# The queue orders of the score loop and the tail set out piece by piece in tables

**Profiler page.** One profiled execution on the slowest core, in us unless ns is written; L12 is line 12 of the kernel. 1 busy time (PEld: TensorE's weight loads), 2 busy tenths in 40 slices (PEclk: granted clock), 3 DMA queues, 4 the chain that ended last, 5 costly groups with the idle time before them and its releaser, 6 DMA issues.

```text
span 261.2 us, 4318 instructions; the slowest of 8 cores (257.8 to 261.2 us)
## 1 busy us (share of the span) xinstructions
PE 240.6 (92%) x1699; PEld 131.5 (50%) x1699; DVE 161.5 (62%) x263; ACT 123.5 (47%) x246; POOL 107.5 (41%) x68
## 2 busy tenths in 40 slices
...
GB/s 167 224 324 297 193 322 250 152 261 278 4 4 33 3 0 0 3 141 331 326 67 3 0 0 4 0 3 1 0 3 0 0 3 0 0 3 0 0 1 40
DMA packets 8379, 22.43 MB, mean 86 GB/s; under 512 B 2384, under 2 KB 3928, under 8 KB 7720
## 3 DMA queue, kind: packets, MB, share of 16 engines
...
## 4 chain that ended last, share of the span: by engine, by line
PE 80%; DVE 7%; DMA 5%; ACT 4%; issue 1%; SPq 1%; DVEq 0%
PE v_bank L1519 13%; PE s_bank L1498 9%; PE s_bank L1504 8%; DMA shared<-in_qk 5%; PE m_bank L1472 4%; PE v_bank L1533 4%; DVE maxes L1040 4%; PE m_bank L1785 3%; PE m_bank L1450 2%; PE w_bank L1564 2%; PE m_bank L1374 1%; PE m_bank L1689 1%; PE w_bank L1553 1%; PE m_bank L1360 1%; PE w_bank L1397 1%; PE w_bank L1710 1%
## 5 line engine op out<-in xcount | busy, mean ns | idle before, releaser
L1040 DVE TENSOR_REDUCE maxes<-m_bank 128x1 f32<-128x801 f32 (+1 forms) x64 | 60.4, 982 | 25.3 <-PE m_bank L1472 22.0
L707 POOL TENSOR_TENSOR shared<-shared 128x1024 f32<-128x1024 f32 x24 | 57.1, 2379 | 26.9 <-ACT shared L842 24.2
L842 ACT ACTIVATE shared<-s_bank 128x512 f32<-128x512 f32 (+1 forms) x78 | 44.0, 596 | 39.5 <-PE s_bank L1504 39.1
L1498 PE MATMUL s_bank<-q_both,keys 128*64 128x512 f16 x208 | 40.6, 386 | 0.8 <-ACT shared L844 0.5
L1519 PE MATMUL v_bank<-shared,kv_area 128*64 128x512 f32 (+1 forms) x156 | 40.8, 601 | 0.0
L1504 PE MATMUL s_bank<-q_shift,keys 65*64 65x512 f16 x208 | 40.0, 380 | 0.0
L717 POOL TENSOR_TENSOR x_res<-x_res,turned_area 128x256 f32<-128x256 f32 x4 | 3.8, 952 | 80.2 <-DVE queries_area L210 80.2
L1498 PEld LDWEIGHTS s_bank<-q_both,keys 128*64 128x64 f16 x208 | 11.7, 108 | 24.2 <-ACT shared L842 9.5
L1092 DVE TENSOR_TENSOR shared<-shared 128x512 f32<-128x512 f32 (+1 forms) x24 | 16.5, 689 | 6.2 <-ACT shared L844 5.2
L1504 PEld LDWEIGHTS s_bank<-q_shift,keys 65*64 65x64 f16 x208 | 11.8, 109 | 15.3 <-issue 11.3
L844 ACT ACTIVATE shared<-s_bank 128x512 f32<-128x512 f32 (+1 forms) x26 | 15.2, 596 | 6.6 <-PE s_bank L1504 6.5
...
## 6 DMA issues: line engine op xcount, KB each, us to landing
...
```

Source lines behind the costliest of these rows:

```text
L707: pool.tensor_tensor(sums[b % 2][:, :, :], before[:, :, :], probs[k % RING][:, :, :], ALU.add).then_inc(sum_added[b % 2], 1)
L842: act.activation(probs[k % RING][0:rows(t), half, :], s_bank[u % 2][0:rows(t), :], ACT.Exp).then_inc(exp_done, 1)
L1040: dve.tensor_reduce(maxes[:, g, part:part + 1], m_bank[k][:, 0:end - first], AX.X, ALU.max).then_inc(max_taken, 1)
L1498: pe.matmul(part, k_both[b][:, keys_at], unit_queries(q_both, b, u), start=True, stop=False)
```

**Starting point.**

| | us |
|---|---|
| median of 3 runs | 262.34 (262.03 to 262.73) |
| the profiled execution's own time | 263.01 |
| span of its slowest core (core 1; cores 257.8 to 261.2) | 261.2 |
| busy on that core: TensorE, VectorE, ScalarE, GpSimd | 240.6, 161.5, 123.5, 107.5 |
| TensorE's share of the chain that ended last | 80% |
| setup, loop, tail in the span (read from the chain) | 0 to 54, 54 to 187, 187 to 261 |

**Computes.**

```python
x = x + _L0_xattn_ref(_layernorm(x), ctx_512, ...)   # 16 heads, softmax over 1601 rows of rotated context
x = x + _L0_attn_ref(_layernorm(x), ...)             # self attention over 64 tokens, one head
x = x + _L0_ffn_ref(_layernorm(x), ...)              # gelu, top 4 of 16 blocks kept
x = x + _L1_xattn_ref(_layernorm(x), ctx_512[:, :64], ...)   # 16 heads, causal
x = x + _L1_attn_ref(_layernorm(x), ...)             # one shared key and value head
x = x + _L1_ffn_ref(_layernorm(x), ...)              # top 2 of 8 experts

# inside _L0_xattn_ref
scores = jnp.einsum('bhsr,bhlr->bhsl', q_r, k_r)
attn = jax.nn.softmax(scores, axis=-1)
ctx_c = jnp.einsum('bhsl,bld->bhsd', attn, kv_rope)
```

**Modification.** The order of pieces becomes four sets of tables, one for each engine: what stands behind unit u of batch b (PE_BEHIND, ACT_BEHIND), one list for VectorE and one for GpSimd, and separate lists for the tails of TensorE and ScalarE. Some pieces are split, so that their parts can stand apart: norm into statistics and rows (VectorE), lin_products into halves, hide into router, marks and hide (TensorE), marks and hide (ScalarE), mix into invert_sum and mix, gating into gating and gate_shares, mask into single quarters. Every instruction that computes is kept, with its shape; context gets one more wait.

```diff
-VALUES_U = {7: (0,), 8: (1,), 10: (2,), 11: (3,), 13: (4,), 14: (5,), 16: (6,), 17: (7,), 19: (8,), 21: (9,), 23: (10,), 25: (11,)}
-LAST_VALUES_U = 1
-HOLD_U = 5
-SUMS_U = 9
-OUT_U = 23
-SHIFT_U = 24
-KEY_HIGH_U, KEY_LOW_MAX = 5, 6
-TURN_U = (18, 21)
-
-LAST_BATCH_U, LAST_HOLD_U = 1, (2, 15)
-LAST_LAG = 2
-LAST_VALUES = {4: (0,), 5: (1, 2), 6: (3, 4)} | {u: (u - LAST_LAG,) for u in range(7, 15)} | {17: (13, 14), 18: (15, 16)} | {u: (u - LAST_LAG,) for u in range(19, UNITS)}
-LAST_SUMS_U = (9, 17)
-LAST_INVERT_U, LAST_NORM_U, HALF_NORM_U = (10, 12), 14, 19
-HALF_OUT_U, HALF_ADD_U = 22, 24
...
-EARLY = {0: (("context",),), 5: (("turn", "att0", 0),), 14: (("lin", 0, 0), ("vals", 0, 0),), 17: (("scores", 0, 0),),
-         19: (("probs", 0, 0),), 21: (("mix", 0, 0),), 22: (("norm", "ffn", 0),), 24: (("turn", "ffn", 0),)}
-LATER = (("hide", 0, 0), ("hide", 0, 1), ("hide", 0, 2), ("hide", 0, 3), ("finish",), ("table", 0), ("mask", 0, 0), ("mask", 0, 1),
...
-LATER = (("hide", 0, 0), ("hide", 0, 1), ("hide", 0, 2), ("hide", 0, 3), ("finish",), ("table", 0), ("mask", 0, 0), ("mask", 0, 1),
-         ("norm", "att0", 1), ("join", 1), ("ffn", 0, 0), ("ffn", 0, 1), ("ffn", 0, 2), ("ffn", 0, 3), ("turn", "att0", 1), ("norm", "cross", 0), ("lin", 0, 1), ("vals", 0, 1), ("scores", 0, 1),
-         ("turn", "cross", 0), ("probs", 0, 1), ("mix", 0, 1), ("xq", 0), ("norm", "ffn", 1), ("causal", 0), ("xscores", 0, 0), ("turn", "ffn", 1),
-         ("xscores", 0, 1), ("xturn", 0, 0), ("hide", 1, 0), ("xturn", 0, 1), ("xmix", 0, 0), ("hide", 1, 1), ("hide", 1, 2), ("widen", 0),
-         ("xmix", 0, 1), ("hide", 1, 3), ("xback", 0), ("table", 1), ("mask", 1, 0), ("mask", 1, 1), ("xout", 0), ("norm", "att1", 0), ("ffn", 1, 0), ("ffn", 1, 1), ("ffn", 1, 2), ("ffn", 1, 3),
-         ("turn", "att1", 0), ("norm", "cross", 1), ("lin", 1, 0), ("vals", 1, 0), ("turn", "cross", 1), ("xq", 1), ("scores", 1, 0), ("causal", 1), ("xscores", 1, 0),
-         ("widen", 1), ("probs", 1, 0), ("xscores", 1, 1), ("mix", 1, 0), ("xturn", 1, 0), ("xturn", 1, 1), ("norm", "experts", 0), ("xmix", 1, 0),
...
+PE_BEHIND = {(0, 1): (("find_two", 1, 0),), (0, 2): (("turn_keys", 2, (0,)),), (0, 4): (("find_two", 1, 2),), (0, 6): (("values", 0, 0),),
+             (0, 8): (("find_two", 1, 4), ("turn_keys", 2, (1,))), (0, 10): (("values", 0, 1), ("find_two", 1, 6)), (0, 12): (("values", 0, 2),),
+             (0, 14): (("find_two", 1, 8),), (0, 15): (("values", 0, 3),), (0, 17): (("find_two", 1, 10),), (0, 19): (("values", 0, 4),),
+             (0, 20): (("find_two", 1, 12),), (0, 21): (("values", 0, 5),), (0, 22): (("values", 0, 6), ("find_two", 1, 14)),
+             (0, 24): (("values", 0, 7), ("values", 0, 8), ("shift_rows", 1), ("values", 0, 9)), (1, 0): (("find_two", 2, 0), ("values", 0, 10), ("values", 0, 11)),
+             (1, 1): (("values", 0, 12),), (1, 2): (("add_keys", 0),), (1, 3): (("find_two", 2, 2),), (1, 5): (("values", 1, 0),), (1, 7): (("find_two", 2, 4),),
+             (1, 8): (("values", 1, 1),), (1, 9): (("values", 1, 2),), (1, 11): (("find_two", 2, 6),), (1, 12): (("values", 1, 3),),
+             (1, 14): (("turn_keys", 3, (0,)), ("find_two", 2, 8)), (1, 15): (("values", 1, 4),), (1, 17): (("find_two", 2, 10), ("values", 1, 5)),
+             (1, 18): (("values", 1, 6), ("find_two", 2, 12)), (1, 20): (("values", 1, 7),), (1, 21): (("find_two", 2, 14), ("turn_keys", 3, (1,)), ("values", 1, 8)),
+             (1, 23): (("values", 1, 9),), (1, 24): (("shift_rows", 2), ("values", 1, 10)), (2, 0): (("values", 1, 11),), (2, 2): (("find_two", 3, 0),),
+             (2, 3): (("add_keys", 1), ("values", 1, 12)), (2, 4): (("find_two", 3, 2),), (2, 6): (("values", 2, 0), ("values", 2, 1)), (2, 8): (("find_two", 3, 4),),
+             (2, 9): (("values", 2, 2), ("values", 2, 3)), (2, 11): (("find_two", 3, 6),), (2, 13): (("values", 2, 4),),
+             (2, 14): (("find_two", 3, 8), ("project_out", 0, 1), ("find_two", 3, 10)), (2, 15): (("values", 2, 5),), (2, 17): (("find_two", 3, 12),),
+             (2, 19): (("values", 2, 6), ("values", 2, 7)), (2, 21): (("find_two", 3, 14), ("values", 2, 8)), (2, 22): (("values", 2, 9),),
+             (2, 24): (("shift_rows", 3),), (2, 25): (("values", 2, 10), ("context",)), (3, 1): (("values", 2, 11),), (3, 3): (("turn", "att0", 0), ("values", 2, 12)),
+             (3, 4): (("lin_products", 0, 0, 0), ("last_values", 0), ("last_values", 1), ("last_values", 2)), (3, 6): (("last_values", 3), ("last_values", 4)),
+             (3, 8): (("add_keys", 2),), (3, 10): (("last_values", 5), ("last_values", 6)),
+             (3, 11): (("last_values", 7), ("lin_products", 0, 0, 1), ("vals_product", 0, 0)), (3, 12): (("last_values", 8), ("last_values", 9), ("last_values", 10)),
+             (3, 14): (("last_values", 11), ("last_values", 12)), (3, 16): (("scores", 0, 0),), (3, 17): (("last_values", 13), ("last_values", 14)),
+             (3, 19): (("add_keys", 3), ("turn_probs", 0, 0)), (3, 20): (("last_values", 15),), (3, 21): (("last_values", 16),), (3, 22): (("mix", 0, 0),),
+             (3, 24): (("last_values", 17), ("last_values", 18), ("last_values", 19), ("last_values", 20), ("last_values", 21), ("last_values", 22))}
+PE_TAIL = (("last_values", 23), ("turn", "ffn", 0), ("project_out", 1, 3), ("router", 0), ("hide", 0, 0), ("hide", 0, 1), ("hide", 0, 2), ("last_values", 24),
+           ("last_values", 25), ("add_keys", 4), ("marks", 0), ("hide", 0, 3), ("mask", 0, 0), ("mask", 0, 1), ("project_out", 1, 4), ("join_weights", 1),
+           ("join_row", 1), ("ffn", 0, 0), ("ffn", 0, 1), ("ffn", 0, 2), ("turn", "att0", 1), ("ffn", 0, 3), ("lin_products", 0, 1, 0), ("lin_products", 0, 1, 1),
+           ("vals_product", 0, 1), ("turn", "cross", 0), ("scores", 0, 1), ("xq_product", 0), ("turn_probs", 0, 1), ("causal", 0), ("mix", 0, 1), ("xscores", 0, 0),
+           ("xscores", 0, 1), ("turn", "ffn", 1), ("router", 1), ("hide", 1, 0), ("xturn", 0, 0), ("hide", 1, 1), ("xturn", 0, 1), ("xmix", 0, 0), ("xmix", 0, 1),
+           ("hide", 1, 2), ("marks", 1), ("hide", 1, 3), ("xback", 0), ("mask", 1, 0), ("mask", 1, 1), ("xout", 0), ("ffn", 1, 0), ("ffn", 1, 1), ("ffn", 1, 2),
+           ("ffn", 1, 3), ("turn", "att1", 0), ("lin_products", 1, 0, 0), ("lin_products", 1, 0, 1), ("vals_product", 1, 0), ("turn", "cross", 1), ("xq_product", 1),
+           ("causal", 1), ("scores", 1, 0), ("xscores", 1, 0), ("turn_probs", 1, 0), ("xscores", 1, 1), ("xturn", 1, 0), ("mix", 1, 0), ("xturn", 1, 1), ("xmix", 1, 0),
+           ("xmix", 1, 1), ("turn", "experts", 0), ("xback", 1), ("gating", 0), ("xout", 1), ("expert_pair", 0, 0), ("expert_pair", 0, 1), ("turn", "att1", 1),
+           ("gate_turn", 0), ("lin_products", 1, 1, 0), ("lin_products", 1, 1, 1), ("vals_product", 1, 1), ("scores", 1, 1), ("expert_pair", 0, 2), ("turn_probs", 1, 1),
+           ("mix", 1, 1), ("gate_bias", 0), ("expert_pair", 0, 3), ("turn", "experts", 1), ("gating", 1), ("expert_pair", 1, 0), ("expert_pair", 1, 1), ("gate_turn", 1),
+           ("expert_pair", 1, 2), ("gate_bias", 1), ("expert_pair", 1, 3))
+ACT_BEHIND = {(0, 6): (("copy_keys", 2, (0,)),), (0, 12): (("copy_keys", 2, (1,)),), (0, 13): (("key_highs", 3),), (0, 24): (("shift_copy", 1),), (1, 3): (("hold", 0),),
+              (1, 17): (("copy_keys", 3, (0,)),), (1, 23): (("copy_keys", 3, (1,)),), (1, 24): (("shift_copy", 2),), (2, 4): (("hold", 1),),
+              (2, 18): (("norm", "att0", 0),), (2, 24): (("shift_copy", 3),), (2, 25): (("context",),), (3, 2): (("turn", "att0", 0),), (3, 3): (("hold", 2),),
+              (3, 6): (("lin_copy", 0, 0),), (3, 14): (("hold", 3),), (3, 15): (("vals_copy", 0, 0),), (3, 17): (("scores", 0, 0),), (3, 19): (("turn_probs", 0, 0),),
+              (3, 22): (("norm", "ffn", 0),)}
+ACT_TAIL = (("turn", "ffn", 0), ("hide", 0, 0), ("hide", 0, 1), ("hide", 0, 2), ("marks", 0), ("hide", 0, 3), ("table",), ("norm", "att0", 1), ("join", 1),
...
+DVE_LOOP = (("take_max", 1, 0), ("take_max", 1, 1), ("join", 0), ("take_max", 1, 2), ("take_max", 1, 3), ("take_max", 1, 4), ("take_max", 1, 5), ("take_max", 1, 6),
+            ("take_max", 1, 7), ("take_max", 1, 8), ("take_max", 1, 9), ("take_max", 1, 10), ("take_max", 1, 11), ("take_max", 1, 12), ("take_max", 1, 13),
+            ("last_lows",), ("take_max", 1, 14), ("take_max", 1, 15), ("shift", 1), ("add_probs", 0, 9), ("add_probs", 0, 10), ("add_probs", 0, 11),
+            ("add_probs", 0, 12), ("take_max", 2, 0), ("take_max", 2, 1), ("take_max", 2, 2), ("take_max", 2, 3), ("invert", 0, 0), ("take_max", 2, 4),
+            ("take_max", 2, 5), ("invert", 0, 1), ("take_max", 2, 6), ("normalise", 0), ("take_max", 2, 7), ("take_max", 2, 8), ("take_max", 2, 9), ("take_max", 2, 10),
+            ("take_max", 2, 11), ("take_max", 2, 12), ("take_max", 2, 13), ("take_max", 2, 14), ("take_max", 2, 15), ("shift", 2), ("add_probs", 1, 9),
```

(337 more changed lines are left out.)

117 lines of the change are left out of this document (56 added, 61 removed).

**Forecast.** The prediction took TensorE's queue to bound the kernel where the change acts. From 262.3 us it took 3.0 for the loop and 1.3 for the tail, giving 258.0 us, between 255.3 and 261.0, with chance 0.83 of faster.

**After the run.** The kernel now needs 2.6% less time.

The changed kernel took 255.51 us (255.07 to 256.86) against 262.53 us (262.03 to 263.43): ratio 0.9737, 95% interval 0.9713 to 0.9760. That is 7.0 us less, where 4.3 were forecast. All times are medians of executions in which no core ran much longer at a lower granted clock than usual; one of 265.1, one of 274.6 and one of 292.9 us, of three later kernels, are left out.

What follows compares the result with a forecast made beforehand.

Steps and rivals of the forecast that it cites:

- the loop gives only time in which TensorE waits: Loop: TensorE busy 36.49 of 37.0 us in the last batch, so only idle time can go; no product removed or shortened.
- the three waits of 1.0 us: Loop: a find_two stands behind the reductions of the one before; 3.0 us in all, all taken off.
- The loop's term: Loop: three find_two waits of 1.0 us go as the tables put more work between the pieces; 3.0 us saved.
- the small waits for exponentials: Loop: 0.5 us of waits behind exponentials, for which the forecast took nothing off.
- The tail's term: Tail: products of the other token tile or another stage go ahead of three TensorE waits; 1.3 us counted of 3.0.
- the waits of 1.2, 1.0 and 0.8 us: Tail: TensorE waits at mix, the transpose of the probabilities and xturn; 3.0 us that could go.
- the 1.7 us that the forecast gave back: Tail: part of the 3.0 us of waits that dependent steps behind them take back, leaving 1.3 us.
- The way to a slower kernel: Loop: gathered values fill the ring of seven, ScalarE then scores wait, 1.0 us in each of four batches; slower 0.07.
- The 264.6 us: Whole kernel, slower case: 262.3 - 3.0 + 4.0 + 1.3, with four ring waits and the tail's 1.3 us lost; slower 0.07.

**Why the forecast was right in its direction and short in its size.**

**The main cause.** The kernel got 7.0 us faster (262.53 to 255.51 us) because TensorE, on which the loop and most of the tail wait (80% of the chain that ended last), stopped waiting: all of its 1699 products are kept, with their length, and from 54 to 185 us its idle time fell from 3.8 us to none. On a core whose clock was undisturbed the time between the first shift product (ahead of the first score unit) and the end fell from 208.6 to 200.4 us, 8.2 us:

| part | us | shown by |
|---|---|---|
| batches 0 to 2 of the loop | 4.7 | the new tables for them alone, with GpSimd's new list: same three steps as the whole change, and 0.9 us less in the tail; kernel 258.01 us |
| tail: the other tile's work ahead of waits | 1.25 | the tail's TensorE and ScalarE queues put back: the step from the last score to the first expert product 54.08 instead of 52.82 us |
| tail: GpSimd's widening away from VectorE's norm row | 1.1 | put back alone: the same step 53.96 instead of 52.82 us |
| rest, batch 3 above all | 1.1 | read from the traces, no run of its own |

**That the loop gives only time in which TensorE waits** was right in kind: no product got shorter. So was where the three waits of 1.0 us come from, the second row-maxima piece (find_two) of a batch standing too close behind the first: with only these put back to two bare units apart in the changed kernel it took 260.91 us, 5.4 us more, and the wait of 1.0 us was back in all three batches. These three make 3.2 of the 5.4 us; the rest are waits that came on top, the largest (1.1 us) behind a VectorE product that took 3.07 instead of 1.62 us beside GpSimd.

**The loop's term, 3.0 us, was too small; it was 4.7.** It was the listed idle time of three waits for VectorE's reductions, and three things were missing in it. First, a wait costs a little more than its idle time. Before, the timeline of batch 0 reads as follows (start, time, idle time ahead), with a row-maxima piece that waited and then one that did not:

```profile
57.75 0.38 PE L1504 MATMUL s_bank<-q_shift,keys 65*64 65x512 f16 x2
59.12 0.54 PE L1472 MATMUL m_bank<-keys,q_both 64*64 64x512 f16 x8 [0.99 <-DVE maxes L1040]
...
61.56 0.38 PE L1504 MATMUL s_bank<-q_shift,keys 65*64 65x512 f16 x2
61.87 0.53 PE L1472 MATMUL m_bank<-keys,q_both 64*64 64x512 f16 x8
```

From start to start the first pair takes 1.37 us and the second 0.31 us, so a wait listed as 0.99 us costs 1.06 us: without a wait the next product starts 0.07 us before the listed end of the one ahead. Three of them are 3.2 us. Second, the small waits for exponentials were set aside; the one in batch 0 is listed with 0.26 us and costs 0.4. Third, steps without a row among the waits are longer than usual, 0.17 us ahead of another row-maxima piece of batch 0 and 0.13 to 0.14 us ahead of a score unit early in batches 1 and 2. In batch 0 these add up to 1.06 + 0.41 + 0.17 = 1.6 us; the step of batch 0 fell by 3.6 us, of which 1.7 are two value products that moved into batch 1, so 1.9 us were gained. Over the three batches they add up to about 4.05 of the 4.7 us; for the last 0.6 us no single step can be named.

**The waits can't be had one at a time.** The forecast took each off the sum as if it stood alone. With only the first row-maxima piece moved two units earlier in the old kernel (261.50 us), the three steps fell by 1.4 us in all, and not by 3.2. The time saved came back as waits for ScalarE, 0.42 us in each of batches 1 and 2, and in batch 0 as one of 0.59 us for VectorE at the fifth row-maxima piece. That one has a cause of its own: VectorE's product for the low parts of the keys (128x832) took 2.59 instead of 1.37 us, because it fell at another place of a GpSimd product, and ended 0.88 us after it. Two engines are fed at once, VectorE by row-maxima pieces (1.89 us of reductions for each) and ScalarE by score units (0.60 us each, against TensorE's 0.44 us), and a third kind of work between them keeps both ahead. The tables do that, here in batch 0 of the changed kernel's core 3, where a key transpose (L1400) stands between units of the first gap:

```profile
55.29 0.53 PE L1446 MATMUL m_bank<-keys,q_both 64*64 64x512 f16 x8
...
56.31 0.62 PE L1400 MATMUL w_bank<-ident,rope 128*128 128x128 f16 x8
...
57.85 0.54 PE L1446 MATMUL m_bank<-keys,q_both 64*64 64x512 f16 x8
```

The two row-maxima pieces are 2.56 us apart, against 2.51 us before (56.61 to 59.12), so VectorE was not asked to be faster; the idle 0.99 us is filled. That the filling, and not the places of the pieces alone, makes the difference between 1.4 and 4.7 us is read from the traces; no run tried the one without the other.

**The tail's term, 1.3 us, was the right size for what it counted.** It was three waits, 3.0 us, less 1.7 us that dependent steps take back. With the queues of TensorE and ScalarE put back from the feed forward step on, the waits of 1.2, 1.0 and 0.8 us were all there again, and cost 1.25 us net. No row stood behind the 1.7 us that the forecast gave back, so that the size came out is in part luck. That much is given back is seen: in the changed kernel new waits of 0.6 and 0.5 us stand at the transposes of the second tile's cross attention.

**The tail as a whole gave 3.5 us (with batch 3), because a cause was overlooked.** VectorE's norm row ahead of the second tile's cross attention took 1.68 us instead of 0.41 us before the change. It stood in the chain that ended last:

```profile
223.35 1.69 DVE queries_area L210
...
225.09 0.45 PE s_bank L1625 x2
```

and GpSimd's widening of keys ran from 221.12 to 224.88 us, right over it:

```profile
221.12 3.76 POOL L738 TENSOR_TENSOR shared<-queries_area,head_mask 128x1024 f32<-128x1024 f32 x2
```

GpSimd's new list has the widening 19.5 us earlier (194.62 against 214.12 us in the changed kernel with and without this entry put back), where it follows that of the first tile. With this one entry put back the norm row took 1.84 us, and the step 1.14 us more. The Trainium skill (SBUF — State Buffer, Who interferes with whom) says that VectorE and GpSimd share one pair of ports, that tensor_scalar can enter the mode that takes it, and that whoever comes second is blocked until the first is through. The trace agrees: the norm row ended 0.15 us after the widening. VectorE's two late products for the low parts of the keys, in the runs told above, also ended right behind a GpSimd product.

**The way to a slower kernel did not happen.** It was that value products gathering at the end of a batch would fill the ring of seven exponential tiles. They do gather (three behind unit 24 of batch 0 and two behind unit 0 of batch 1), but TensorE waited for nothing in the loop. The 264.6 us given for it also count the tail's 1.3 us twice, since a gain that is lost brings the sum back to 262.3 and not above it: 262.3 - 3.0 + 4.0 makes 263.3 us.

**What stays open.** The measured 7.0 us are less than the 8.2 us of an undisturbed core. In the profiled execution two of eight cores, one of them the slowest, lost 1.7 us in the tail (53.72 + 24.81 instead of 52.82 + 24.03) at a lower granted clock, which explains it for that execution; the times of the others can't be split so. About 1.1 us, mostly in batch 3, where two waits for exponentials of about 0.42 us each went, was not tried by itself. With the new tables for batch 3 and the tail alone the kernel took 261.56 us, and the sum on undisturbed cores fell by 1.7 us and not by 3.5; it had GpSimd's old list (1.1 us) and a wait for ScalarE at the seam that cost 0.66 us, which together make up the difference.
